# Attention B: row maxima from four 32-row products at a time

## The diff under test

The high parts of queries and keys are loaded four more times per head, into all four blocks of 32 rows of two new buffers. `rate` then makes two tiles of 128 queries at once, from four products of 32 rows, each in a row group and a PSUM bank of its own, and of the high parts only; it waits until both earlier tiles have been reduced. A unit has two such calls where it had four, one ahead of the third score and one ahead of the spreading. `scale_max` moves up by two exponentials, `row_max` and `invert` change order, and the wait for the stacked parts moves to the first score.

```diff
--- before.py
+++ after.py
@@ -550,6 +550,7 @@
         sums = st.sb(s, "b_sums", [P, 2, PAIRS, HALF])
         qs = st.sb(s, "b_qs", [P, SLOTS, SEQ], F16)
         ks = st.sb(s, "b_ks", [P, SLOTS, SEQ], F16)
+        q4, k4 = st.sb(s, "b_q4", [P, SLOTS, SEQ], F16), st.sb(s, "b_k4", [P, SLOTS, SEQ], F16)
         ident16 = st.sb(s, "b_ident16", [P, P], F16)
         ones = st.sb(s, "b_ones", [P, HDB])
         warm = st.sb(s, "b_warm", [P, 1])
@@ -562,6 +563,7 @@
         out_ps = st.ps(s, "b_out_ps", [P, 2, 2 * P])
 
         consts, qk_in = st.sem("b_consts"), [st.sem(f"b_qk_in{i}") for i in range(SLOTS)]
+        high_in = [st.sem(f"b_high_in{i}") for i in range(SLOTS)]
         rated, max_ready, nm_ready = st.sem("b_rated"), st.sem("b_max_ready"), st.sem("b_nm_ready")
         spread, shift_ready = st.sem("b_spread"), st.sem("b_shift_ready")
         scored, exp_done, added, pv_done = st.sem("b_scored"), st.sem("b_exp_done"), st.sem("b_added"), st.sem("b_pv_done")
@@ -578,6 +580,10 @@
                 slot = G % SLOTS
                 if G >= SLOTS:
                     sp.wait_ge(scored, 2 * JB * (G - SLOTS + 1))
+                for r in range(TILES):
+                    rows = slice(r * HDB, (r + 1) * HDB)
+                    sp.dma_start(q4[rows, slot, :], q_dram[0, G]).then_inc(high_in[slot], 16)
+                    sp.dma_start(k4[rows, slot, :], k_dram[0, G]).then_inc(high_in[slot], 16)
                 for part in range(3):
                     rows = slice(part * HDB, (part + 1) * HDB)
                     sp.dma_start(qs[rows, slot, :], q_dram[part // 2, G]).then_inc(qk_in[slot], 16)
@@ -589,21 +595,23 @@
 
         @block.tensor
         def _(pe):
-            def rate(n):
-
-                u, t = n // TILES, n % TILES
+            def rate(g):
+
+                u, half = g // 2, g % 2
                 if u >= units:
                     return
                 slot = u // 2 % SLOTS
-                if t == 0 and u % 2 == 0:
-                    pe.wait_ge(qk_in[slot], 96 * (u // 2 // SLOTS + 1))
-                if n >= 2:
-                    pe.wait_ge(max_ready, n - 1)
-                cols = slice(u % 2 * HALF + t * P, u % 2 * HALF + (t + 1) * P)
-                for c in range(2):
-                    last = pe.matmul(max_ps[n % 2][:, c * CH:(c + 1) * CH], qs[0:STACK, slot, cols],
-                                     ks[0:STACK, slot, c * CH:(c + 1) * CH], start=True, stop=True)
-                last.then_inc(rated, 1)
+                if half == 0 and u % 2 == 0:
+                    pe.wait_ge(high_in[slot], 128 * (u // 2 // SLOTS + 1))
+                if g >= 1:
+                    pe.wait_ge(max_ready, 2 * g)
+                for k in range(2):
+                    at = u % 2 * HALF + (2 * half + k) * P
+                    for c in range(2):
+                        rows = slice((2 * k + c) * HDB, (2 * k + c + 1) * HDB)
+                        last = pe.matmul(max_ps[k][:, c * CH:(c + 1) * CH], q4[rows, slot, at:at + P],
+                                         k4[rows, slot, c * CH:(c + 1) * CH], start=True, stop=True)
+                    last.then_inc(rated, 1)
 
             def spread_max(u):
 
@@ -621,6 +629,8 @@
 
                 if j == 0:
                     pe.wait_ge(shift_ready, u + 1)
+                    if u % 2 == 0:
+                        pe.wait_ge(qk_in[u // 2 % SLOTS], 96 * (u // 2 // SLOTS + 1))
                 if j >= 6:
                     pe.wait_ge(exp_done, JB * u + j - 1)
                 elif j >= 3:
@@ -651,26 +661,24 @@
                                          stop=pair == PAIRS - 1, skip_group_check=True)
                 last.then_inc(pv_done, 1)
 
-            for n in range(TILES):
-                rate(n)
+            rate(0)
+            rate(1)
             pe.wait_ge(consts, 3)
             spread_max(0)
-            rate(TILES)
-            rate(TILES + 1)
+            rate(2)
+            rate(3)
             for u in range(units):
-                rate(TILES * (u + 1) + 2)
                 scores(u, 0)
                 scores(u, 1)
                 times_v(u - 1, 0)
-                rate(TILES * (u + 1) + 3)
+                rate(2 * u + 4)
                 scores(u, 2)
                 scores(u, 3)
-                rate(TILES * (u + 2))
                 scores(u, 4)
                 scores(u, 5)
                 times_v(u - 1, 1)
+                rate(2 * u + 5)
                 spread_max(u + 1)
-                rate(TILES * (u + 2) + 1)
                 scores(u, 6)
                 scores(u, 7)
             times_v(units - 1, 0)
@@ -716,9 +724,11 @@
             scale_max(0)
             keep_shift(0)
             for u in range(units):
-                for j in range(6):
+                for j in range(4):
                     exponentiate(u, j)
                 scale_max(u + 1)
+                exponentiate(u, 4)
+                exponentiate(u, 5)
                 evict(u - 1)
                 keep_shift(u + 1)
                 exponentiate(u, 6)
@@ -748,14 +758,14 @@
                 dve.reciprocal(inv[:, u % 2, :], kept[:, u % 2, 1, :]).then_inc(inv_ready, 1)
 
             dve.memset(ks[STACK:P, :, :], SHIFT / HDB).then_inc(consts, 1)
-            for n in range(TILES + 2):
+            for n in range(2 * TILES):
                 row_max(n)
             for u in range(units):
-                row_max(TILES * (u + 1) + 2)
-                row_max(TILES * (u + 1) + 3)
                 row_max(TILES * (u + 2))
+                row_max(TILES * (u + 2) + 1)
                 invert(u - 1)
-                row_max(TILES * (u + 2) + 1)
+                row_max(TILES * (u + 2) + 2)
+                row_max(TILES * (u + 2) + 3)
             invert(units - 1)
 
         @block.gpsimd
```

## What the kernel has to compute

```python
q = (x @ Wq.T).reshape(b, t, N_HEADS, HEAD_DIM)
kv_latent = x @ Wkv_down.T
k = (kv_latent @ Wk_up.T).reshape(b, t, N_HEADS, HEAD_DIM)
v = (kv_latent @ Wv_up.T).reshape(b, t, N_HEADS, HEAD_DIM)
scores = jnp.einsum('bqhd,bkhd->bhqk', q, k) * HEAD_DIM ** (-0.5)
attn = jax.nn.softmax(scores, axis=-1)
out = jnp.einsum('bhqk,bkhd->bqhd', attn, v).reshape(b, t, N_HEADS * HEAD_DIM)
return out @ Wo.T
```

## Where the time went without the edit

| what | value |
|---|---|
| median of three runs | 2250.72 us |
| the profiled execution: its time, its span | 2249.5 us, 2247.7 us |
| 1700 to 1800 us: PE busy | 100.00 us |
| DVE, ACT, POOL busy in the same stretch | 80.53, 76.12, 78.90 us |
| granted TensorE clock in it | 1.00 |
| rating products (L604), whole run | 512 records, 388 ns mean |
| score products (L631) in 1600 to 2100 us | 496 records, 382 ns mean |
| maxima (L738), whole run | 256 x 1203 ns |
| exponentials (L686), whole run | 512 x 602 ns |

### One profiled run, no edit

The page is one execution under the profiler, slowest core; times in us unless marked ns, Lnnn a source line. Parts: engine busy times, 40 slices in busy tenths (PEclk is TensorE's granted clock), DMA queues, the critical chain, the costliest instruction groups (busy, mean ns, idle before and its releaser), DMA issues. The chain is left out here.

```text
span 2247.7 us, 62135 instructions
## 1 busy us (share of the span) xinstructions
PE 2099.7 (93%) x24904; PEld 1428.6 (64%) x24904; DVE 1919.2 (85%) x2618; ACT 1734.8 (77%) x3070; POOL 877.0 (39%) x953
## 2 busy tenths in 40 slices
PE   6799999999999999999999999968779999999877
PEld 4467776777767777777777767754435656566644
DVE  6899999999999999999999999957678788887684
ACT  3789998999989999999999999942357777777532
POOL 4333323333223333333233233233017777777540
PEclk9999999999999999999999999988989999999988
DMA  3799999999999999999999999940141111111001
GB/s 102 119 197 195 195 196 185 195 193 193 193 194 197 194 197 195 191 197 189 198 194 191 194 192 194 197 83 1 35 137 31 30 31 33 34 32 35 9 1 38
DMA packets 1097040, 303.81 MB, mean 135 GB/s; under 512 B 1070256, under 2 KB 1090096, under 8 KB 1096496
## 3 DMA queue, kind: packets, MB, share of 16 engines
q1 hardware_dynamic: 1095888, 299.36, 76.5%
q10 hardware_dynamic: 864, 0.47, 0.1%
HBM read 20.83 MB, written 10.49 MB: 14 GB/s over the span
## 5 line engine op out<-in xcount | busy, mean ns | idle before, releaser
L453 DVE SCALAR_TENSOR_TENSOR a_parts<-a_probs,a_parts 128x1024 f16<-128x1024 f32 x512 | 659.1, 1287 | 79.4 <-ACT a_parts L405 78.7
L364 PE MATMUL a_out_ps<-a_vs,a_pT 128*128 128x128 f16 x4096 | 712.2, 219 | 4.7 <-DMA a_pT<-a_parts 4.6
L366 PE MATMUL a_out_ps<-a_vs,a_pT 128*128 128x128 f16 x4096 | 712.2, 219 | 0.0
L368 PE MATMUL a_out_ps<-a_vs,a_pT 128*128 128x128 f16 x4096 | 712.2, 219 | 0.0
L397 ACT ACTIVATE a_probs<-a_score_ps,a_negmax 128x1024 f32<-128x1024 f32 x512 | 571.4, 1116 | 94.1 <-DVE a_negmax L447 86.6
L447 DVE TENSOR_REDUCE a_negmax<-a_score_ps 128x1 f32<-128x1024 f32 x512 | 622.1, 1215 | 11.0 <-PE a_score_ps L350 7.2
L507 POOL TENSOR_TENSOR a_weighed<-a_own_out,wpost 128x256 f32<-128x256 f32 x256 | 247.1, 965 | 961.3 <-DVE a_parts L453 956.0
L405 ACT ACTIVATE a_parts<-a_probs 128x1024 f16<-128x1024 f32 x512 | 540.3, 1055 | 31.8 <-DMA a_pT<-a_parts 31.0
L364 PEld LDWEIGHTS a_out_ps<-a_vs,a_pT 128*128 128x128 f16 x4096 | 400.8, 98 | 64.8 <-ACT a_own_out L415 4.1
L366 PEld LDWEIGHTS a_out_ps<-a_vs,a_pT 128*128 128x128 f16 x4096 | 400.8, 98 | 59.5
L346 PE MATMUL a_score_ps<-kh,a_qs 128*128 128x512 f16 x1024 | 390.2, 381 | 42.3 <-ACT a_probs L397 34.9
(11 more groups left out here) (221 smaller groups left out, 2262.9 us busy)
## 6 DMA issues: line engine op xcount, KB each, us to landing
a_pT<-a_parts SPq DMA_TRANSPOSE x512, 5.0
b_qs<-q_parts SPq DMA_DIRECT2D x96, 64.0 KB, 1.9
b_ks<-k_parts SPq DMA_DIRECT2D x96, 64.0 KB, 1.9
q_parts<-b_parts SPq DMA_DIRECT2D x32, 128.0 KB, 1.9
k_parts<-b_parts SPq DMA_DIRECT2D x32, 128.0 KB, 1.9
x<-x_dram SPq DMA_DIRECT2D x4, 512.0 KB, 7.6
a_rope<-rope_dram SPq DMA_DIRECT2D x1, 2048.0 KB, 10.4
out_dram<-x SPq DMA_DIRECT2D x4, 512.0 KB, 5.4
```

The lines of the kernel that those rows point to most:

```text
L364: pe.matmul(out[:, 0:D], hi, vs[:, b, 0, j, :], start=j == 0, stop=False, skip_group_check=True)
L366: pe.matmul(out[:, 0:D], hi, vs[:, b, 1, j, :], start=False, stop=False, skip_group_check=True)
L368: last = pe.matmul(out[:, 0:D], lo, vs[:, b, 0, j, :], start=False, stop=j == JB - 1, skip_group_check=True)
L453: dve.scalar_tensor_tensor(out=parts[:, T % RING_P, 1, :], in0=probs[:, T % RING_P, :], scalar=PSCALE, in1=parts[:, T % RING_P, 0, :], op0 ...
```

## Expected

It took chains through ScalarE, which rating only filled, to bound the units, with VectorE near the same length; 64 units cost likeliest 18 us, plus 1 us at the start: 2269 us, 8 in 10 between 2247 and 2285.

## On the chip

New time over old: 1.0055, so slower.

The changed kernel takes 2263.93 us (median of five runs, 2260.58 to 2264.81) against 2251.41 us before (five runs, 2246.54 to 2252.07). The ratio is 1.0055, 95% interval 1.0043 to 1.0066: slower by 0.55%, about 12.5 us. The profiled execution took 2264.17 us with a span of 2262.4 us.

What follows compares the result with a forecast made beforehand.

Steps and rivals of the forecast that it cites:

- ScalarE's chain: Unit's two stretches, spreading to waiting score (1.79 us) and third to sixth score (1.07 us); holds one of four ratings, 0.43 us.
- The price of a pair: Each rating pair on TensorE: 0.21 us plus probably a 0.20 us drain after the change of tile shape, 0.41 us.
- The pair ahead of the spreading: Rating pair put before the spreading of the maxima: delays the chain through ScalarE, counted at 0.41 us.
- the forecast 0.39: Sum per unit in attention B: -0.43 + 2 x 0.41 = +0.39 us; without the drain, 0.
- VectorE's loop: VectorE frees both buffers before the next pair: near the same length, 4.7 us maxima, 0.95 inversion, two handovers.
- The start: Start of the stage: 1 us added to the cost of the units.
- the likeliest 18: Cost over 64 units of attention B: 0 to 25 us, likeliest 18.
- The rival forecast: ScalarE chains in attention B shorten once TensorE is free: 0.3 us a unit back, 2231 us; faster 0.16.

## Afterwards

### Why the prediction was right, and where its steps missed

- It forecast 2269 us, slower, from 2247 to 2285; 2263.93 us was measured, 0.55% above before. The way and the reason held: TensorE was busy all the time, but most of its rating only filled gaps that ScalarE leaves, so that less of it gives little back. TensorE's busy share fell from 100 to 90%, and a unit went from 6.84 to 6.99 us.
- The main cause is order. The change puts one rating pair ahead of the spreading of the maxima, on ScalarE's chain, and the next pair can start only when VectorE has done an inversion and two maxima. Each of the two chains is about 6.97 us long. With the pair behind the spreading alone a unit was 6.97 us (2258.94 us in all), with the inversion behind the maxima alone 6.96 us (2265.74 us), and with both 6.73 us (2247.56 us, 16 us less than the change). The 32-row products and loads of the change in the order of before gave 6.73 us and 2246.47 us, slightly less than the kernel before (2250.47 us beside these runs), so neither of them makes the units longer.
- The price of a pair (four 32-row products at once, the rating of two tiles) was forecast too dear: 0.21 us of streaming and 0.20 us of drain, 0.41 us in all, and 0.32 us was measured. A change of tile shape does show as 0.20 to 0.23 us ahead of the next weight load, but this overlaps the end of the products: that load starts at 1806.45 us, and the record of the four products ends at 1806.52. The Trainium skill, "TensorEngine Tiling (Array Packing)", section "Key Properties", says that changing the tiling mode drains TensorE; the idle time of 0.20 to 0.23 us ahead of the load at each change in a unit of the changed kernel agrees. With the pair moved behind the spreading, the change between these two shows only 0.10 us.
- The pair ahead of the spreading was charged in full, as 0.41 us on ScalarE's chain. It gave 0.10 us back, since ScalarE copies the output (0.37 us) while TensorE rates: from the spreading to the score that waits took 1.79 us before and 1.69 after. So ScalarE's chain grew by 0.32 - 0.10 - 0.12 (the pair ahead of the third score, 0.32 against 0.44 us) = 0.10 us, not by the forecast 0.39. That makes 6.94, near the 6.96 us that a unit took with the inversion moved alone, where only this chain was left.
- VectorE's loop, from the output copy over inversion and maxima to the next pair, was named as near the same length and put into the sum with nothing. It was the second limit, and set the last 0.03 us of a unit; more important, it hid what undoing the other chain gives a unit: 0.02 us with the pair moved alone, 0.26 with the inversion moved as well.
- The start was forecast at 1 us, without a reason, and cost about 5. 3.3 us were lost up to the second spreading: 1.0 where the first rating waits for eight loads and not six, 0.3 up to the first spreading, 0.5 where the first score waits for both pairs of the next unit, and 1.45 behind that score, where both pairs waited for VectorE. Another 1.9 us were lost in the two units after it, at whose beginning TensorE's granted clock was still 0.50 (1.2 GHz). With the pair behind the spreading 2.2 of the 5.2 us came back. The 1.9 us don't need the order of the change: with the 32-row products in the order of before, the same two units took 1.9 us longer than before as well.
- The missed steps went opposite ways: the units cost about 8 us and not the likeliest 18, the start 5 and not 1. Together they make the 13.4 us by which the stage is longer in the traces, from first load to last spreading (456.4 against 443.0 us). That the total came nearer to the forecast than its two terms did is luck.
- The rival forecast was that ScalarE's chains shorten once TensorE is free, by 0.3 us a unit. No run had a unit more than 0.12 us shorter than before, and that was the one rating in front of the third score.

### What to carry to other kernels

An engine that is busy all the time may only be filling another one's waits: look for the last part of the stage that lacks its work (here the last unit, which rates nothing: from its third score to its sixth it took 1.07 us, just as long as a unit that rates in between) and see whether the time is the same there. When filler work is made cheaper, put what is left of it behind the instruction that starts the other engine's chain, not ahead of it. And when a buffer scheme frees two buffers at once instead of one at a time, add up the loop through their reader, with all that stands in the reader's list between; if undoing one suspect brings nothing, undo both before either is acquitted.

### What the runs showed that was not expected

Two chains, one through ScalarE and one through VectorE, came to 6.96 and 6.97 us a unit, so that two edits worth 0.02 and 0.03 us alone were worth 0.26 together. And TensorE's granted clock stayed at 0.50 (1.2 GHz) for longer at the start of the stage, until about 1690 us, where in the kernel before it was at 1.00 (2.4 GHz) from 1680 us. In the 5 us from 1680 TensorE had been busy 3.35 us in the changed kernel, and in the 5 us from 1675 4.54 us in the one before. With the 32-row products in the order of before the clock was late as well: it was 0.50 until 20 us behind the first load of the stage and 0.64 over the next 5, where the kernel before was at 1.00 from 17 us behind its first load. Both late kernels have the lighter ratings; that these, or the gaps between them, held the clock down was not tried by itself. The Trainium skill, "TensorE: Matmul & The Clock Gate", section "Why this matters for your kernels", advises to keep TensorE busy to get and hold the full clock; the order in which the changed kernel and the one before reach it agrees.
